# Patch stage of a fused transformer block: transposes placed inside the first product, the last position evicted by VectorE

**Trace summary.** How to read it: one execution, slowest core, us unless ns; L and a number is a source line. 1 busy time by engine, 2 the same in 40 slices (tenths; PEclk the granted TensorE clock), 3 DMA queues, 4 the chain that set the end, 5 groups by cost and what they waited for, 6 DMA issues and landing times.

```text
span 380.5 us, 9673 instructions
## 1 busy us (share of the span) xinstructions
PE 350.0 (92%) x3332; PEld 302.6 (80%) x3332; DVE 282.3 (74%) x570; ACT 192.0 (50%) x471; POOL 104.4 (27%) x176
## 2 busy tenths in 40 slices
PE   4979988898999999999994899999999999999992
PEld 2657666787888887888863699899999999999991
DVE  1865688988888888888899627438787787877860
ACT  1472255544555555555564145246575665656640
POOL 5542532122222222222000400423333424224221
PEclk9999999999999999999998599999999999999998
DMA  7572039940000000000002686954665657563100
GB/s 185 146 246 70 30 120 350 349 149 27 26 26 25 25 25 25 25 25 25 25 27 95 209 301 234 361 195 152 218 223 185 250 170 252 187 204 132 32 2 0
DMA packets 24998, 50.89 MB, mean 134 GB/s; under 512 B 2206, under 2 KB 15239, under 8 KB 24847
## 3 DMA queue, kind: packets, MB, share of 16 engines
q1 hardware_dynamic: 21351, 42.15, 33.4%
q0 software_dynamic: 2816, 7.64, 6.1%
q10 hardware_dynamic: 808, 0.79, 0.7%
HBM read 44.37 MB, written 7.21 MB: 136 GB/s over the span
## 4 chain that ended last, share of the span: by engine, by line
PE 71%; DVE 13%; DMA 5%; issue 3%; POOL 3%; ACT 3%; SPq 1%; DVEq 0%; POOLq 0%; ACTq 0%
PE bank L1069 18%; PE bank L1081 12%; PE bank L888 5%; PE bank L960 5%; DMA rows_room<-token_rows,from_row 4%; PE bank L980 4%; PE bank L900 4%; PE bank L1094 4%; PE bank L1031 4%; DVE w_ring L1450 3%; PE bank L1038 3%; DVE smax L1443 3%; ACT experts L641 3%; PE bank L894 2%; PE bank L996 2%
## 5 line engine op out<-in xcount | busy, mean ns | idle before, releaser
L1069 PE MATMUL bank<-blkT,w_ring 128*128 128x128 f32 x704 | 83.6, 278 | 0.0
L1069 PEld LDWEIGHTS bank<-blkT,w_ring 128*128 128x128 f32 x704 | 82.1, 194 | 0.2
L775 ACT ACTIVATE rows_room<-bank,b1T 128x128 f32<-128x128 f32 x176 | 49.8, 366 | 28.8 <-PE bank L1069 28.7
L730 ACT ACTIVATE w_ring<-w_ring 114x456 f32<-114x456 f32 x64 | 36.4, 582 | 33.5 <-DVE w_ring L1450 33.4
L765 ACT ACTIVATE w_up<-experts 128x1024 fp32r x34 | 34.1, 1050 | 35.5 <-PE bank L1081 32.4
L571 POOL DMA_INDIRECT rows_room<-token_rows,from_row x22 | 22.9, 1043 | 78.6 <-DVE blk_out L1595 72.5
L1443 DVE TENSOR_REDUCE smax<-bank 114x4 f32<-114x456 f32 x64 | 38.7, 625 | 3.5 <-PE bank L980 3.3
L513 POOL TENSOR_TENSOR rs<-mv,eps 114x1 f32<-114x1 f32 (+2 forms) x23 | 4.4, 190 | 132.4 <-DVE mv L1535 99.6
L1582 DVE TENSOR_TENSOR w_low<-experts,w_up 128x1024 fp32r<-128x1024 f32 x34 | 40.0, 1219 | 0.1
L1081 PE MATMUL bank<-w_up,act_up 128*128 128x256 f32 x136 | 39.9, 293 | 0.0
L1450 DVE TENSOR_TENSOR w_ring<-bank,smax 114x456 f32<-114x456 f32 x64 | 38.6, 623 | 0.0
(11 more groups left out here) (177 smaller groups left out, 644.7 us busy)
## 6 DMA issues: line engine op xcount, KB each, us to landing
w_ring<-in_L_ffn_w_dram SPq DMA_DIRECT2D x22, 1024.0 KB, 4.9
experts<-in_L_ffn_w_dram SPq DMA_DIRECT2D x8, 1024.0 KB, 12.3
token_rows<-work SPq DMA_DIRECT2D x16, 228.0 KB
experts<-in_x_dram SPq DMA_DIRECT2D x3, 576.0 KB, 7.2
rows_room<-in_txt_dram SPq DMA_DIRECT2D x1, 1232.0 KB
attn_w<-in_L_ffn_b_dram SPq DMA_DIRECT2D x1, 1024.0 KB, 8.9
experts<-in_L_tok_W_proj_dram ACTq DMA_DIRECT2D x2, 384.0 KB, 5.8
experts<-in_L_attn_w_attn_dram SPq DMA_DIRECT2D x1, 768.0 KB, 4.8
```

The lines of the kernel that those rows point to most:

```text
L730: act.activation(probs[:, g, :, :], probs[:, g, :, :], ACT.Exp, scale=float(DK) ** -0.5)\
L775: ins = act.activation(actT[:, par, c, :], bank[2 * par + c // 4][:, c % 4 * 128:(c % 4 + 1) * 128], ACT.Gelu, bias=b1T[:, bass.ds(e * FC ...
L1069: ins = pe.matmul(bank[2 * par + n][:, j * 128:(j + 1) * 128], w1_now[:, slot, c, f * 128:(f + 1) * 128], blkT[:, par, c, :], start=(c == ...
```

**Timings so far.**

- time, median of 3 runs: 382.81 us (382.31 to 383.17)
- profiled execution: 382.35 us, span 380.5 us
- PE busy: 350.0 us (92%)
- VectorE (DVE) busy: 282.3 us (74%)
- ScalarE (ACT) busy: 192.0 us (50%)
- GpSimd (POOL) busy: 104.4 us (27%)
- mean granted TensorE clock: 0.978
- share of PE in the chain that ended last: 71%
- share of DVE in it: 13%

**Computes.**

```python
# 16 images 3x96x96, patches of 16x16 -> 36 tokens of 768 values; 77 text tokens of 256 values
z = layernorm(patches) * ln1_g + ln1_b                 # per patch, over 768
z = einsum('bnp,pe->bne', z, W_proj) + b_proj          # 768 -> 256
z = layernorm(z) * ln2_g + ln2_b
h = concat([concat([cls, z]) + pos_emb, txt])          # 114 tokens per image
h = h + attention(layernorm(h))                        # 16 heads, causal
h = h + top1_of_8_experts(layernorm(h))                # 256 -> 1024 -> 256, exact gelu
```

**Modification.** PE's order changes: three idle passes fewer ahead of the first transposes and two fewer behind the third, the transposes of position 3 between the two halves of the first product, those of positions 4 and 5 behind it. The last position's transposes go to banks 6 and 7, and VectorE, not ScalarE, evicts them, behind its last normalisation and ahead of the first tile. GpSimd's first addition to the position rows waits for the last normalisation.

```diff
+        def patch_bank(w):
+            return 6 if w == G - 1 else 2 * (w % 2)
...
             pool.wait_ge(ld_z, Z_LOADS)
+            pool.wait_ge(px_norm, G)
             add_ln2_b(0)
...
             def patch_evict(w):
-                par = w % 2
+                first = patch_bank(w)
                 act.wait_ge(px_T, w + 1)
                 for c in range(PC):
-                    src = bank[2 * par + c // 3][:, (c % 3) * R:(c % 3 + 1) * R]
+                    src = bank[first + c // 3][:, (c % 3) * R:(c % 3 + 1) * R]
...
-            for w in range(G):
+            for w in range(G - 1):
                 patch_evict(w)
...
             def patch_T(w):
-                par = w % 2
+                first = patch_bank(w)
                 pe.wait_ge(px_norm, w + 1)
-                if w >= 2:
+                if 2 <= w < G - 1:
                     pe.wait_ge(px_Tcopied, w - 1)
                 for c in range(PC):
-                    ins = pe.transpose(bank[2 * par + c // 3][:, (c % 3) * R:(c % 3 + 1) * R],
+                    ins = pe.transpose(bank[first + c // 3][:, (c % 3) * R:(c % 3 + 1) * R],
...
-            def patch_mm(t):
+            def patch_mm(t, passes=range(PC)):
                 a, u = t // WP, t % WP
-                pe.wait_ge(px_Tcopied, 2 * u + 2)
+                pe.wait_ge(px_Tcopied, min(2 * u + 2, G - 1))
+                if u == WP - 1:
+                    pe.wait_ge(last_Tcopied, 1)
                 if t >= 2:
                     pe.wait_ge(pz_biased, t - 1)
-                for c in range(PC):
+                for c in passes:
...
-            keep_awake(24)
+            keep_awake(21)
             patch_T(0)
             keep_awake(4)
             patch_T(1)
             keep_awake(4)
             patch_T(2)
-            keep_awake(4)
+            keep_awake(2)
             pe.wait_ge(ld_patch, PATCH_LOADS)
-            patch_mm(0)
+            patch_mm(0, range(0, PC // 2))
             patch_T(3)
+            patch_mm(0, range(PC // 2, PC))
             patch_T(4)
+            pe.wait_ge(pg_ready, 1)
             patch_T(5)
             patch_mm(1)
             patch_mm(2)
-            pe.wait_ge(pg_ready, 1)
             weight_T(0)
...
+            def last_evict():
+                w = G - 1
+                first = patch_bank(w)
+                dve.wait_ge(px_T, w + 1)
+                for c in range(PC):
+                    src = bank[first + c // 3][:, (c % 3) * R:(c % 3 + 1) * R]
+                    ins = dve.tensor_scalar(pxT[:, c, w // 2, :, w % 2, :], src.rearrange("p (a r) -> p a r", a=2),
+                                            pg[:, c // 2, 0, c % 2:c % 2 + 1], pg[:, c // 2, 1, c % 2:c % 2 + 1],
+                                            ALU.mult, ALU.add)
+                ins.then_inc(last_Tcopied, 1)
...
             patch_norm(G - 1)
+            last_evict()
             dve.wait_ge(ld_z, Z_LOADS)
             tile_stats(0)
```

**Estimate beforehand.** The prediction took a chain across PE, ScalarE and VectorE up to the third tile's store as the bound; of 4 us gained on PE, VectorE's limit left 0.1 to 0.4 us, giving 382.4 us, range 381.4 to 383.2.

**Outcome.** Change in run time: +0.63%.

The changed kernel takes 384.36 us (median of 20 runs, 382.07 to 387.33) against 382.34 us before (20 runs, 380.9 to 384.0). The ratio of the means is 1.0063, with a 95% interval of 1.0047 to 1.0079: about 2.4 us lost. The profiled execution took 383.38 us, its span is 381.5 us, and its mean granted clock 0.971 (before 0.978).

The account below looks back on a forecast made before the run.

Parts of the forecast that it names:

- Three idle passes fewer bring the first product forward to about 18.0 us: Patch stage, PE: first transposes, evictions and first product start some 0.55 us earlier, the product at about 18.0, not 18.57 us.
- ScalarE's gap closes, the last eviction ends near 24 and the third product near 28 us: Patch stage: ScalarE's 1.55 us gap closes; last eviction ends near 24, not 27.8 us, third product near 28, not 30.7.
- VectorE becomes the limit, with six evictions of 0.2 to 0.25 us and the second tile near 27.8 us: VectorE: six evictions end at 23.8 to 24.0 us before the first tile; second tile near 27.8 instead of 27.41 us.
- The third tile is stored at 33.0 to 33.3 us, 0.1 to 0.4 us earlier: Store that starts the token rows' fill: 33.0 to 33.3 instead of 33.41 us, of 4 us gained on PE.
- The way to the other side that the prediction had named: VectorE's evictions at 0.4 us each delay first tile, class row and stores; fill 0.8 us later, 383.6 us; slower 0.13.
- What follows keeps its order, so little of PE's gain reaches the end: Behind the third tile's store: order unchanged, so of 4 us gained on PE only 0.1 to 0.4 us reaches the end.

**Why the prediction was wrong.**

**The main cause** that the runs show is a gap that the change opens on PE. PE is done with the patch products 2.65 us earlier (38.25 instead of about 40.9 us), while the token rows, on which the attention stage waits, come no earlier. PE idles 2.5 to 3.3 us instead of 0.2, the granted clock falls from 2.4 to 1.2 GHz, and the first projection of the attention stage takes 3.2 to 3.5 us instead of 2.0. From the first statistics on the token rows to the first row maxima, six profiled executions with the clock at 1.00 in between (the kernel before twice, three runs with the gap filled, one with PE's instructions moved) take 8.71 or 8.72 us. Four with 3.4 us at half clock in between (the changed kernel twice and two variants of it) take 9.56 to 9.72 us. In one of them the token rows came 0.2 us earlier than before the change, and the maxima still 0.77 us later.

Opening such a gap in the kernel before, by leaving out five of the six chunks of its last patch product, made that kernel slower by a ratio of 1.0070 (1.0044 to 1.0096), with the token rows coming when they did: the change measures 1.0063 (1.0047 to 1.0079). That kernel also works on other values in the last tile and executes 20 instructions fewer, and half of its trace's 3.6 us arise behind the first row maxima, so that it doesn't show the gap to be the whole of the loss.

**The size.** The means differ by 2.35 us (384.82 less 382.47). The clock's fall puts the maxima back by 0.85 to 1.01 us for 3.4 us at half clock. The mean clock over all timed executions is 0.9759 in 30 of the kernel before and 0.9701 in 20 of the changed one. Twice the shortfall times the span is the time at half clock, 18.3 and 22.9 us, a difference of 4.6 us. At the rate of the traces, an estimate, that is worth 1.1 to 1.4 us, about half of the loss. Among the 20 executions of the changed kernel themselves, each microsecond more at half clock goes with 0.28 us of time, which is the same rate. The Trainium skill (page "TensorE: Matmul & The Clock Gate", section Terms) puts the penalty of a throttled stretch at about its length times the share of pulses withheld, which is half here. By that, an estimate, 3.4 us would cost 1.7 us and 4.6 us would cost 2.3; these traces show less, and the measurement decides. What makes up the other microsecond stays open: the two profiled executions of the changed kernel, with 383.38 and 383.53 us below its mean at about its mean clock (0.971 and 0.972), don't hold it.

Step by step:

- *Three idle passes fewer bring the first product forward to about 18.0 us.* It started at 17.80 us. Right.
- *ScalarE's gap closes, the last eviction ends near 24 and the third product near 28 us.* The gap went to 0.26 us, the ends were 24.0 and 27.4 us. Right.
- *VectorE becomes the limit, with six evictions of 0.2 to 0.25 us and the second tile near 27.8 us.* The six took 1.80 us, 0.30 each; the 0.2 to 0.25 us had no row behind it and was too low by a fifth to a half. They started earlier than forecast (22.20 us) and so ended at 24.0 us all the same; the second tile started at 27.71 us. Right in its mechanism, its end by luck.
- *The third tile is stored at 33.0 to 33.3 us, 0.1 to 0.4 us earlier.* It was finished at 32.91 us, but stored at 33.69 us in one trace and 33.01 us in the other, as in the program of SyncE it stands behind the placements, which wait for the late first store. The first statistics on the token rows came 0.44 us later in the one and 0.22 us earlier in the other. The way to the other side that the prediction had named, a late first tile that holds up the stores, was priced at 0.8 us; it is the smaller part.
- *What follows keeps its order, so little of PE's gain reaches the end.* This step failed. The order was kept, but PE's gain was priced only where it reaches the end, and the wait that it turns into was put at nothing. PE is done 2.65 us earlier and idles 2.5 to 3.3 us just ahead of work on the critical path, where it had idled 0.18 us; the clock falls, and the first row maxima come 0.8 to 1.3 us later. No term of the sum held this wait. The range, 381.4 to 383.2 us around 382.4, had no room for it.

**What the other runs add.** With VectorE's first tile put ahead of the last eviction, the token rows came 0.6 to 1.2 us earlier than in the two traces of the changed kernel and the loss fell to a ratio of 1.0027 (1.0000 to 1.0054), with the clock still falling: earlier token rows pay, but they are not what had been lost. Filling the gap with 14 idle passes kept the clock up (projection 2.01 us) and still left 1.0048 (1.0025 to 1.0071), so no run shows the kernel's time recovered by the clock alone. A likely reason is that the passes add PE instructions: 16 waits that hold nothing up where they stand, put at the head of PE's program in the kernel before, made it slower by 1.0040 (1.0020 to 1.0060). By which path that costs time stays open. In the changed kernel 11 such waits, which put PE's instructions nearly back to where they were before the change, left its loss at 1.0059 (1.0035 to 1.0083).

**What to carry to other kernels.**

When an engine is made to finish a stage early, look at what it does next: if it then waits for the same event as before, the gain is a gap, and on TensorE the gap can be charged to the first work behind it. Read the idle time ahead of the next stage's first matmul, and move the event that ends it (here the third store) before shortening what stands ahead of it. Idle passes as a cure have to be timed in the whole kernel, as their instructions alone can cost as much as they save: here 16 added waits cost 1.5 us.

**What the runs showed of the hardware.**

- Gaps of about one size threw the clock for different times: with 2.42 to 3.28 us of idle PE it was low for 3.4 us in four traces, with 3.05 us in another for 6.8 us.
- Half clock cost less than half of its length: 3.4 us of it put the first row maxima back by 0.85 to 1.01 us, and 6.8 us by 1.66 us.
- Eight more executed PE instructions at the head of the program, ahead of any work, made the kernel 1.5 us slower (1.0040), with a later block's indirect load at 6.81 us in its trace, instead of 6.01. The four traces with added waits or idle passes in the kernel before, or with idle passes in the changed one, have this load at 6.7 to 6.9 us; the other seven at 6.0 us or less.
- Evicting 128x96 values from PSUM with a scale and a bias took VectorE 0.30 us (1.80 us for six) and ScalarE 0.33 us (3.97 us for twelve).
